# Loads of one pair of one chain, and a mask schedule that starts anew in each slab

### What does this kernel compute?

```python
support = x @ weight                       # x 8192x64, weight 64x64
mask = (adj != 0)                          # adj 8192x8192, fp32, 256 MB
rank = cumsum(mask, axis=1); deg = rank[:, -1:]
k = minimum(deg, 100)
pos = rank - (deg - k)
w = mask * where(pos > 0, 0.5 ** (k - pos), 0.0)
out = layernorm(x + w @ support + bias)    # over the 64 columns, eps 1e-5
```

### Which lines change?

Loads were of one pair for the first two and the last eight steps of each chain, and of two pairs (2 MB, 16 KB in each partition) between. Now each is of one pair (1 MB, 8 KB in each partition), in a half of a ring tile, with the half's own semaphore; the ring keeps its 8 MB. The number of steps that masks are made ahead was 4, and 3, 2 and 1 from steps 100, 108 and 116. Now it goes by the place in the slab: in the first slab 4, 3, 2, 1 from steps 0, 6, 14, 24, and in each later one 1, 2, 3, 2, 1 from steps 0, 1, 3, 12, 22. Up to four comparisons instead of three may be made in a step.

```diff
-    AHEAD = ((0, 4), (100, 3), (108, 2), (116, 1))
-    SINGLE = 8
+    AHEAD_FIRST = ((0, 4), (6, 3), (14, 2), (24, 1))
+    AHEAD = ((0, 1), (1, 2), (3, 3), (12, 2), (22, 1))
     TWO = 2
-    MOST = 3
+    MOST = 4
...
-        units = [(c, i, 1) for i in range(TWO) for c in CS]
-        units += [(c, i, TWO) for i in range(TWO, STEPS - SINGLE, TWO) for c in CS]
-        units += [(c, i, 1) for i in range(STEPS - SINGLE, STEPS) for c in CS]
+        units = [(c, i, 1) for i in range(STEPS) for c in CS]
...
         def compared_by(i):
-            j = min(STEPS, i + [ahead for first, ahead in AHEAD if i >= first][-1]) - 1
+            slab, n = divmod(i, PAIRS)
+            j = min(STEPS, i + [ahead for first, ahead in (AHEAD if slab else AHEAD_FIRST) if n >= first][-1]) - 1
             return max(masks_made.index((j, c)) for c in CS) + 1
```

### Where does the old version spend its time?

How to read it: one execution, slowest core, us unless ns; L and a number is a source line. 1 busy time by engine, 2 the same in 40 slices (tenths; PEclk the granted TensorE clock), 3 DMA queues, 4 the chain that set the end, 5 groups by cost and what they waited for, 6 DMA issues and landing times.

```text
span 696.4 us, 8576 instructions
## 1 busy us (share of the span) xinstructions
PE 609.4 (88%) x2794; PEld 262.7 (38%) x2794; DVE 570.5 (82%) x849; ACT 530.5 (76%) x529; POOL 149.5 (21%) x198
## 2 busy tenths in 40 slices
PE   3797579789899998789888999978888999999995
PEld 3342224233335433333334443323333544444443
DVE  3997997787889898677888899767888788988983
ACT  0876469678786887678787798858778689999993
POOL 5011232112111232111111133211111133212121
PEclk9999999999999999999999999999999999999998
DMA  8999999999999999999999999999999989999960
GB/s 320 432 425 426 427 425 373 407 426 423 426 426 425 428 422 426 364 427 427 422 428 420 398 404 426 372 404 428 424 426 424 373 336 404 392 375 418 419 267 32
DMA packets 26268, 275.86 MB, mean 396 GB/s; under 512 B 7024, under 2 KB 7024, under 8 KB 8432
## 3 DMA queue, kind: packets, MB, share of 16 engines
q1 hardware_dynamic: 21408, 273.18, 95.1%
q0 software_dynamic: 4576, 2.11, 1.1%
q10 hardware_dynamic: 240, 0.02, 0.0%
HBM read 272.66 MB, written 2.10 MB: 395 GB/s over the span
## 4 chain that ended last, share of the span: by engine, by line
DMA 39%; PE 35%; DVE 19%; issue 5%; ACT 1%; DVEq 1%; POOLq 0%; POOL 0%; SPq 0%
DMA adj_ring<-in_adj_blocks 37%; PE acc L745 14%; PE count L717 13%; DVE mask L494 7%; PE count L713 6%; DVE mask L512 6%; DVE mask L492 4%; DMA x_cols<-in_x_columns 1%; PE acc L759 1%; PE count L795 1%; DVE sums L595 1%; DVE support L579 1%; ACT wts L449 1%; DVEq L491 0%; DVE y L603 0%
## 5 line engine op out<-in xcount | busy, mean ns | idle before, releaser
L449 ACT ACTIVATE wts<-count,shift 128x1024 uint16<-128x1024 f32 x256 | 281.3, 1114 | 128.0 <-PE count L717 128.0
L745 PE MATMUL acc<-wts,support 128*128 128x512 bf16 x1024 | 300.7, 380 | 0.8 <-DVE y L603 0.6
L447 ACT ACTIVATE wts<-count 128x1024 uint16<-128x1024 f32 x256 | 248.7, 1021 | 8.2 <-PE count L717 7.7
L492 DVE TENSOR_SCALAR mask<-adj_ring,absent 128x1024 bf16<-128x1024 f32 x256 | 192.6, 752 | 75.6 <-DMA adj_ring<-in_adj_blocks 60.8
L413 POOL DMA_DIRECT2D rows<-mask x128 | 112.4, 878 | 525.5 <-DVE mask L512 510.8
L717 PE MATMUL count<-mask,count_all 128*128 128x512 bf16 x512 | 154.2, 383 | 58.8 <-DVE mask L512 58.8
L512 DVE TENSOR_TENSOR mask<-mask,wts 32x1024 bf16<-32x1024 bf16 x248 | 166.4, 687 | 25.9 <-ACT wts L449 20.2
L494 DVE TENSOR_SCALAR mask<-adj_ring 128x1024 bf16<-128x1024 f32 x256 | 184.3, 720 | 0.0
L713 PE MATMUL count<-mask,count_lo 128*128 128x512 bf16 x512 | 153.3, 381 | 3.5 <-ACT wts L447 2.0
L717 PE MATMUL count<-mask,count_hi 128*128 128x512 bf16 x512 | 153.7, 382 | 1.8 <-ACT wts L449 1.8
L745 PEld LDWEIGHTS acc<-wts,support 128*128 128x128 f16 x1024 | 100.1, 98 | 124.1 <-issue 5.1
(11 more groups left out here) (85 smaller groups left out, 96.6 us busy)
## 6 DMA issues: line engine op xcount, KB each, us to landing
adj_ring<-in_adj_blocks SPq DMA_DIRECT2D x118, 2048.0 KB, 15.8
adj_ring<-in_adj_blocks SPq DMA_DIRECT2D x20, 1024.0 KB, 14.8
x_cols<-in_x_columns SPq DMA_DIRECT2D x1, 2048.0 KB, 8.8
rows<-mask POOLq DMA_DIRECT2D x128, 4.0 KB, 5.9
sums<-in_adj_blocks SPq DMA_DIRECT2D x32, 64.0 KB, 12.1
out<-y POOLq DMA_DIRECT2D x6, 256.0 KB, 9.1
out<-y SPq DMA_DIRECT2D x2, 256.0 KB, 2.0
bias_sb<-in_bias ACTq DMA_DIRECT2D x2, 0.2 KB, 5.4
```

What stands on the lines that cost most here:

```text
L447: act.activation(bits, count[c][:, :], ACT.Relu, scale=float(FIELD)).then_inc(wts_ready[c], 1)
L449: act.activation(bits, count[c][:, :], ACT.Relu, bias=shift[:, 0:1], scale=float(FIELD))\
L492: dve.tensor_scalar(mask[j][:, HI, c, :], ring[:, first + HI, :], 0.0, absent[:, 0:1], ALU.not_equal, ALU.add)
L745: mm(halves_of(acc[c])[h], support[:, place_of(n), b, :, :].rearrange("p d s -> p (d s)"), wts[c][e % WTS][:, h * BANK:(h + 1) * BANK], st ...
```

### What were the times without the change?

| | before |
|---|---|
| median of 3, us | 698.85 |
| profiled execution, us | 698.2 |
| its span, us | 696.4 |
| PE / DVE / ACT / POOL busy | 88% / 82% / 76% / 21% |
| queue of the loads, share of the 16 DMA engines | 95.1% |
| HBM read | 272.66 MB, 395 GB/s over the span |
| granted clock of TensorE | 0.992 |

### What did the forecast say?

Loads were to bound the kernel to about 547 us, then PE; 4 to 8 and 6.5 us gained, 4 to 5 lost, given as 5.5 to 9.5 us less, minus a little for slab ends: 692.5 us, between 681 and 706.

### Did it help?

The kernel now needs 1.2% more time.

The changed kernel took 706.55 us in the median of 6 (705.68 to 708.38), the kernel before 698.4 us beside it. The ratio is 1.0118, with a 95% interval of 1.0101 to 1.0134. The profiled execution has a span of 703.9 us, 7.5 us longer than before.

A forecast was written before the change was run, and what follows sets the result against it.

The forecast's parts named there:

- Loads set the pace up to about 547 us, then TensorE is full: Whole kernel before: loads bound it at 425 GB/s until about 547 us, then PE without a gap to 684.7 us.
- The last loads leave about 12 us of matmul work, and a lag two steps shorter takes 4 to 8 us from this: Last slab's end: loads landing at an estimated 672 us leave 12 us of matmuls; a shorter lag saves 4 to 8.
- Runs of 8 KB cost 1%, over some 430 us, 4 to 5 us: Loads in shorter runs: 421 instead of 425 GB/s, 1% of some 430 us, 4 to 5 us more.
- Where TensorE is full, loads of 1 MB moved 421 GB/s and loads of 2 MB 398, so finer loads give 6.5 us: Stretches with PE full, an estimated 130 us: 1 MB loads raise 398 GB/s to 421, giving 5% or 6.5 us.
- The number of issues costs nothing: Load queue: more issues should cost nothing, as the queue issues far ahead of the landings.
- The sum: Whole kernel: gains and costs together 5.5 to 9.5 us less, minus a little for the slab ends, giving 692.5 us.
- The way to the other side: Whole kernel: loads bound nearly everything, 8 KB runs cost 1.2 to 2% of 640 us, 706 us; chance of slower 0.27.

### Why was the prediction wrong?

The main cause of the slowdown is the length of the runs: 8 KB in a partition instead of 16 KB. With padding in the ring of tiles that only cut the kernel before's 2 MB loads into such runs, and the same 138 loads, ring and masks, the kernel took 704.51 us against 698.54 us; 256 loads of 1 MB that kept 16 KB runs took 699.04 us. In the changed kernel's trace two 8 KB packets take 626 ns by the median where one of 16 KB takes 613, and a DMA engine is busy 682.3 us in the mean instead of 672.5. The last load is complete at 682.3 us instead of 674.4, and the end follows it by 22 us in both kernels. With the padding alone TensorE is late from the last slab's first steps on: the first weights of step 97 of 128 come 4.1 us later than before, those of the last step 5.2 us.

The prediction was 692.5 us between 681 and 706, with faster as the likely outcome; it was 706.55 us and slower. By its steps:

- "Loads set the pace up to about 547 us, then TensorE is full" was right for the kernel before. What it left out is that loads and TensorE ended together: the last load was complete at 674.4 us, and 4.1 us later the weights of the last step began. In no kernel tried was that distance under 3.5 us, so a load that was later by more than about 0.6 us had to show.
- "The last loads leave about 12 us of matmul work, and a lag two steps shorter takes 4 to 8 us from this" is the step that failed. (The lag is how far TensorE is behind the loads, seen by when ScalarE starts the first weights of a step.) The new mask schedule did shorten it in the middle: at step 97 the weights began 11.1 us after the load was complete, before 24.1 us, and so 5 us earlier in time although the load was 8.0 us later. But the last slab gave that back, since with the old schedule the lag ran out there as well: at step 113 the kernels were level (616.3 us after, 616.8 before), at the last step the distance was 3.8 us after and 4.1 before. The 12 us were no backlog but the fixed rest behind the last load: from its completion to the last sums it is 10.3 us before (674.4 to 684.7) and 9.9 us after (682.3 to 692.2). With the new schedule alone, loads as before, the kernel took 701.57 us against 699.02, slower and not faster. Of the change's 1.18% this may be a part; what in the schedule costs it was not isolated.
- "Runs of 8 KB cost 1%, over some 430 us, 4 to 5 us" had the mechanism right and the size wrong. The rate was read off one window at the kernel's end (421 against 425 GB/s); in three windows in which loads set the pace (from 60, 160 and 500 us) the changed kernel moved 418 to 420 where the other moved 425 to 427, 1.6%. At step 97 the load was already 8.0 us late. From the packets: 15,104 of 16 KB fall away, each 13 ns longer when cut in two by the medians, over 16 engines an estimate of 12.3 us; measured in the mean of the engines are 9.8 us, or 10 ns for a cut.
- "Where TensorE is full, loads of 1 MB moved 421 GB/s and loads of 2 MB 398, so finer loads give 6.5 us" misread a rate. In that stretch a load waits for a place in the ring, so the rate says how fast places come free. With the loads of the change and the old schedule the queue moved 386 GB/s from 560 to 600 us, before 390; with 256 loads of 1 MB in 16 KB runs, given back by 2 MB, it moved 399 from 600 to 620 us, before 398. The changed kernel, with both parts of the change, did keep its queue fuller there (417 GB/s from 560 to 600 us), and yet its last load was 7.9 us late, as that of step 97 had been (8.0).
- "The number of issues costs nothing" held: 1.0014, with 1.0 to 1.0027, for 256 loads instead of 138.
- The sum had a small slip too: 4 to 8 us and 6.5 us less, and 4 to 5 us more, make 5.5 to 10.5 us less and not 5.5 to 9.5, and from 398 to 421 GB/s it is nearer 6% than 5%. Neither changes the outcome.
- The way to the other side that it named was that 8 KB runs cost 1.2 to 2% with no lag won back, at 706 us. This is in the main what happened, with 1.6% in the rate and no lag won back at the end. It got 0.27, too little, as the sum counted the lag as a gain whatever came.

The Trainium skill (DMA: Bandwidth & Descriptors, section "Why small descriptors are slow (HBM only)") tells of a fixed overhead of about 3 cycles per packet on the DMA engine's internal bus. By that an estimate for 8 KB against 16 KB, at one cycle per 32 bytes, is 0.6% more. The direction agrees with this case, but the 13 ns measured on 613 are 2.1%, and the busy time of the engines grew by 1.5% (9.8 us on 672.5); the measurement decides.

### What carries over to other kernels?

Here, with the DMA engines full, splitting 2 MB loads in two cost at most 0.27% as long as the runs stayed as long: split by even and odd partitions and not along the free dimension, and compare how long the engines are busy with the packets before judging. Taking away a lag between loads and matmuls gains something only if it is still there when the last load lands, so measure that distance, from load complete to the last step, before counting on it. A rate read where loads wait for places tells how fast places come free, and not what the queue can do.

### What did the runs show of the hardware that was not expected?

- A load to partitions 0 to 63 and one to 64 to 127, queued one behind the other, moved 215 GB/s together (from 60 to 80 us), where the same bytes as even and odd partitions moved 426: the kernel took at least 1193.55 us against 699.04. The DMA share was 1.01 in both, so a full share does not mean full speed.
- The 16 engines drift apart on a queue that never runs dry. In the changed kernel the first engine finished its part of a load 2.1 us before the last one at step 17, 11.1 us at step 97, and 10.0 us at the last step. In the kernel before it was 7.6 us at step 101 and 2.4 us at the last step; between them lie the last slab's pauses, in which loads waited for places. So the first engine was done with the last load at 672.2 us in the changed kernel and at 672.0 before, and the whole delay is in the last one, 682.3 against 674.4. With the padding alone, under the old schedule, the first was late as well (677.2, and 679.7 for the last). The runs do not show which engine is the slow one, nor why. A load is as late as its last engine, and the Trainium skill (DMA: Bandwidth & Descriptors, section "Why a DMA increments its semaphore by 16 and not by 1") says the same, that the engines finish independently and only the full 16 mean that all data landed.
